# Loading the 64 leftover rows of each expert's Wd once, and filling the other partition half on ACT and DVE

**Trace summary.** One profiled execution on the slowest core, in us unless ns is written; L12 is line 12 of the kernel. 1 busy time (PEld: TensorE's weight loads), 2 busy tenths in 40 slices (PEclk: granted clock), 3 DMA queues, 4 the chain that ended last, 5 costly groups with the idle time before them and its releaser, 6 DMA issues.

```text
span 671.0 us, 14544 instructions
## 1 busy us (share of the span) xinstructions
PE 586.6 (87%) x5118; PEld 503.9 (75%) x5119; DVE 424.8 (63%) x837; ACT 277.8 (41%) x464; POOL 254.2 (38%) x212
## 2 busy tenths in 40 slices
PE   4899898989889897129999999999999999999870
PEld 3687584857576673119999999999999999999850
DVE  2645847576666736665867766767768777668410
ACT  1431222313131211206755565556756766656310
POOL 5000030220303031242465655645566665665330
PEclk9999998999899898658999999999999999999986
DMA  8703030412021000746999999898999999996654
GB/s 306 253 2 113 1 114 1 112 21 90 32 80 47 0 32 1 203 142 179 249 246 242 227 235 245 212 204 243 263 255 245 229 266 272 259 254 153 146 93 145
DMA packets 95193, 107.57 MB, mean 160 GB/s; under 512 B 26304, under 2 KB 60096, under 8 KB 95136
## 3 DMA queue, kind: packets, MB, share of 16 engines
q1 hardware_dynamic: 81280, 78.36, 40.4%
q0 software_dynamic: 13888, 28.88, 20.7%
HBM read 87.75 MB, written 21.55 MB: 163 GB/s over the span
## 4 chain that ended last, share of the span: by engine, by line
PE 55%; issue 22%; DMA 7%; POOL 6%; DVE 6%; ACT 1%; SPq 1%; POOLq 0%; DVEq 0%; ACTq 0%
PE pair L910 17%; PE bank L910 12%; PE bank L934 11%; POOL list_scratch L570 3%; PE tpair L682 3%; PE tpair L883 3%; PE bank L709 2%; DMA ctx_sb<-xn_scratch,idx 2%; DMA x_scratch<-ctx_sb,back 2%; PE bank L740 2%; PE tpair L884 1%; POOL x_scratch L607 1%; POOL rstd L519 1%; PE bank L732 1%; DMA x_in<-in_x_dram 1%
## 5 line engine op out<-in xcount | busy, mean ns | idle before, releaser
L607 POOL DMA_INDIRECT x_scratch<-ctx_sb,back x64 | 125.0, 1953 | 124.3 <-issue 52.5
L519 POOL TENSOR_TENSOR rstd<-vare,neghalf 128x1 f32<-128x1 f32 x24 | 13.6, 565 | 190.2 <-DVE vare L1156 189.9
L595 POOL DMA_INDIRECT ctx_sb<-xn_scratch,idx x64 | 72.0, 1126 | 34.7 <-issue 22.3
L910 PE MATMUL bank<-xT_hi,gu_hi 128*128 128x208 f32 x256 | 73.1, 286 | 0.0
L910 PE MATMUL bank<-xT_lo,gu_hi 128*128 128x208 f32 x256 | 71.6, 280 | 0.0
L910 PE MATMUL bank<-xT_hi,gu_lo 128*128 128x208 f32 x256 | 71.2, 278 | 0.0
L910 PE MATMUL pair<-xT_lo,cgu_hi 128*128 128x208 f32 x256 | 70.6, 276 | 0.0
L910 PE MATMUL pair<-xT_hi,cgu_lo 128*128 128x208 f32 x256 | 70.1, 274 | 0.0
L910 PE MATMUL pair<-xT_hi,cgu_hi 128*128 128x208 f32 x256 | 69.9, 273 | 0.0
L1401 DVE TENSOR_TENSOR dn_lo<-wvT,dn_hi 128x1024 fp32r<-128x1024 f32 x32 | 39.3, 1228 | 25.8 <-ACT cdn_hi L1096 17.3
L883 PE MATMUL tpair<-ident,ctx_sb 128*128 128x128 f32 x128 | 33.1, 320 | 20.8 <-DMA ctx_sb<-xn_scratch,idx 20.8
(11 more groups left out here) (218 smaller groups left out, 1559.4 us busy)
## 6 DMA issues: line engine op xcount, KB each, us to landing
wvT<-in_L_ffn_Wd_dram SPq DMA_DIRECT2D x33, 256.0 KB, 4.8
wvT<-in_L_ffn_Wd_dram SPq DMA_DIRECT2D x66, 128.0 KB, 5.4
ctx_sb<-in_ctx_dram SPq DMA_DIRECT2D x8, 1024.0 KB, 5.2
wqT<-in_L_ffn_Wg_dram SPq DMA_DIRECT2D x17, 384.0 KB, 5.2
wqT<-in_L_ffn_Wu_dram SPq DMA_DIRECT2D x17, 384.0 KB, 6.4
wkT<-in_L_ffn_Wg_dram SPq DMA_DIRECT2D x16, 384.0 KB, 5.0
wkT<-in_L_ffn_Wu_dram SPq DMA_DIRECT2D x16, 384.0 KB, 6.2
woT<-in_L_ffn_cWg_dram SPq DMA_DIRECT2D x17, 256.0 KB, 6.1
```

The lines of the kernel that those rows point to most:

```text
L519: nc.gpsimd.tensor_tensor(rstd[:, col:col + 1], vare[:, col:col + 1], neghalf[:, :], ALU.pow).then_inc(sig[f"{n}_rstd"], 1)
L595: return nc.gpsimd.indirect_dma_start(dst, None, xn_dram, bass.IndirectOffsetOnAxis(ap=at, axis=0))
L607: return nc.gpsimd.indirect_dma_start(acc_dram, bass.IndirectOffsetOnAxis(ap=at, axis=0), src, None, compute_op=ALU.add)
L910: last = nc.tensor.matmul(dst, lhsT(pw, c), xs[px][:, c, :], start=(c == 0 and n == 0), stop=(c == NC - 1 and n == 2))
```

**Starting point.**

| | before |
|---|---|
| median of 3 runs | 671.57 us (671.04 to 674.8) |
| profiled execution, its own time | 673.06 us |
| its span in the profile | 671.0 us |
| PE busy | 586.6 us (87%) |
| PEld busy | 503.9 us (75%) |
| DVE busy | 424.8 us (63%) |
| ACT busy | 277.8 us (41%) |
| POOL busy | 254.2 us (38%) |
| DMA moved | 107.57 MB |

**Task.**

```python
x = x + xattn(layernorm(x), ctx, mask)          # 16 x 64 tokens of width 512
x = x + attn(layernorm(x), w_q, w_k, w_v, w_o)
x = x + ffn(layernorm(x), gate_w, Wg, Wu, Wd, cWg, cWu, cWd)

# ffn: 32 experts, the 4 best for each token, inner width 192 (128 for the 16 small ones)
g = jnp.einsum('th,ehi->eti', x2d, Wg)
u = jnp.einsum('th,ehi->eti', x2d, Wu)
a = jax.nn.silu(g) * u * cw.T[:, :, None]
large = jnp.einsum('eti,eih->th', a, Wd)        # Wd[e] is 192 x 512 float32
small = the same with cWg, cWu, cWd, one for two experts
out = large + 0.05 * small
```

**Patch.** Of the three transfers that brought Wd of an expert, one is dropped: slab 1 is now loaded in partitions 64 to 127 only. `d_hi` becomes three copies where it was one (slab 0; slab 1 from its loaded half to the same half; slab 1 from that half to the other half), and `d_lo` likewise three subtractions. The waits on loads count two transfers for three. In `block_c` the matmul of slab 1 takes 64 rows.

```diff
             def load_d(x, dst, q):
                 w = Wd[bass.ds(x, 1)].rearrange("o i d -> (o i) d")
                 sp.dma_start(dst[:, 0, :], w[FI - P:FI, :]).then_inc(q, DMA)
-                for half in range(2):
-                    sp.dma_start(dst[half * F2:(half + 1) * F2, 1, :], w[0:F2, :]).then_inc(q, DMA)
+                sp.dma_start(dst[P - F2:P, 1, :], w[0:F2, :]).then_inc(q, DMA)
...
-                pe.wait_ge(sv["c_w_loaded"], (k + 1) * (8 * DMA))
+                pe.wait_ge(sv["c_w_loaded"], (k + 1) * (7 * DMA))
...
-                    last = nc.tensor.matmul(y_bank[0][:, :], act_a[:, j, 0:P], rhs, start=(j == 0), stop=(j == 2))
+                    rows = slice(F2 if j == 1 else 0, P)
+                    last = nc.tensor.matmul(y_bank[0][:, :], act_a[rows, j, 0:P], rhs[rows, :], start=(j == 0),
+                                            stop=(j == 2))
...
             def d_hi(x):
-                act.wait_ge(d_loaded[x.par], (x.half + 1) * (3 * DMA))
+                act.wait_ge(d_loaded[x.par], (x.half + 1) * (2 * DMA))
...
-                last = copy(dn[x.par][0][:, :, :], raw_d[x.par])
+                copy(dn[x.par][0][:, 0, :], raw_d[x.par][:, 0, :])
+                copy(dn[x.par][0][F2:P, 1, :], raw_d[x.par][F2:P, 1, :])
+                last = copy(dn[x.par][0][0:F2, 1, :], raw_d[x.par][F2:P, 1, :])
...
             def d_lo(x):
                 dve.wait_ge(sg["dhi_done"], x.e + 1 + CREDIT)
-                last = lo(dn[x.par], raw_d[x.par], lambda t: t[:, :, :])
+                hi, low = dn[x.par]
+                lo(dn[x.par], raw_d[x.par][:, 0, :], lambda t: t[:, 0, :])
+                for half in range(2):
+                    last = v.tensor_tensor(low[half * F2:(half + 1) * F2, 1, :], raw_d[x.par][F2:P, 1, :],
+                                           plain(hi[F2:P, 1, :]), ALU.subtract)
```

**Predicted.** The prediction took PE to set the pace in the expert stage; at the ends, +0.7 - 0.5 gave +0.2 us on 671.6, so 671.8 us, 8 times in 10 between 669.5 and 674.0.

**Effect.** Change in run time: +0.98%.

| | before | after |
|---|---|---|
| median | 672.71 us (670.54 to 675.09, 12 runs) | 679.61 us (676.6 to 683.18, 12 runs) |
| span of the profiled execution | 671.0 us | 677.7 us |
| DMA moved | 107.57 MB | 103.26 MB |
| DVE / ACT busy | 424.8 / 277.8 us | 448.3 / 304.9 us |
| PE busy | 586.6 us | 586.8 us |

The kernel became slower: ratio 1.0098, 95% interval 1.008 to 1.0117. PE does the same work and is busy as long as before, so look for the loss where PE waits or runs at a lower clock. The windows of the kernel after show where; the columns are those of the earlier trace rows: stretch, length, busy PE, PEld, DVE, ACT, POOL, granted clock, DMA share, GB/s.

What follows compares the result with a forecast made beforehand.

Steps and rivals of the forecast that it cites:

- the saved transfers buy nothing: Expert stage: 4.2 MB less, about 16 us of DMA time, buys nearly nothing because PE waits for no transfer there.
- The added work: Expert stage, each expert: three ACT copies for one add 0.8 us, three DVE subtractions for one add 0.8 us.
- The step that failed: Expert stage: only the down projection, one whole gate and up later, wants the results, so the delay is hidden.
- That PE, busy 60.00 of 60.00 us between 540 and 600 us, had nothing to lose to other engines: Expert stage, 540 to 600 us: PE sets the pace at full clock; DVE rises to about 50 us, ACT about 43.
- The strongest way to a slower kernel: Experts with few tokens: DVE ends later, PE waits 0.3 us in half of them, clock falls: 677 us; slower 0.09.
- The two ends: ACT's copy near 622 us adds 0.6 to 0.8 us; less load beside first gather and last addition saves up to 0.5.

**Why the prediction was wrong.**

The forecast was 671.8 us, between 669.5 and 674.0; the kernel took 679.61. The main cause of the slower time: on DVE the scaling of the previous expert's result stands behind the subtractions for Wd, and with the longer work ahead of it it came 1.3 to 2.7 us later after each gate and up (7.29 us for 5.37 in the step of expert 14). It releases POOL's additions, and behind these, in POOL's program, stand the gathers for a later expert. Where experts of at most 128 tokens follow one another, PE then waited for gathered rows: 3.4 us in three waits between 460 and 600 us, where it had waited 0.3 us, with the clock down after the longest. The stage from the second expert's first gate-and-up matmul to the last expert's took 6.3 us longer (320.4 us for 314.1), of +6.9 us in the median. With the loads as before and only the copies and subtractions made in three parts, the kernel took 681.87 us against 673.03, so the operations alone bring the loss. With all of the change, and only the scaling moved ahead of the subtractions, the stage took 314.4 us in two profiled executions, without those waits. The median was then 676.27 us against 673.03: somewhat more than half of the loss is gone.

- **That the saved transfers buy nothing** held. With the load reduced and the operations as before the kernel took 672.8 us against 673.03.
- **The added work** was sized rightly, for one expert: +0.81 us of copies on ACT, +0.85 us of subtractions on DVE, forecast at 0.8 each. In line they cost a little more. In the profile of the kernel before, an operation begins about 0.1 us ahead of the end of the one in front of it (a copy of 1.04 us at 460.52, the next at 461.45); ACT's three copies follow without that overlap. The Trainium skill, page ScalarE: Activation LUTs, section What ACT_TABLE_LOAD costs, prices an ACTIVATE with immediate scale and bias at 186 ns plus 0.833 ns for each column; the estimate from that, 613 ns at 512 columns, is what these copies took (613 ns on 128 partitions, 617 and 618 ns on 64). So half the partitions save nothing: the three copies pass 1.5 times the columns of the one of 1024, and took 1848 ns for its 1042.
- **The step that failed** is that the results are wanted only by the down projection, one gate and up later, so that the delay is hidden. It is true of the high and low parts of Wd themselves: between 460 and 600 us PE never waited for them. But it asked only who reads what the slower operations write, and not what stands behind them in the same engine's program. The scaling reads neither tile and came later all the same, and through it the gathers: the one that PE waited 1.95 us for was issued 13.4 us behind the gate and up of four experts earlier, where it was 11.5 before, 12.5 with the copies or the subtractions alone in three parts, and 8.6 with the scaling moved ahead. The Trainium skill, page TensorE: Matmul & The Clock Gate, section Architectural detail: the array is 16× 32×32, not 1× 128×128, says that ACT and DVE are strict FIFOs, and GpSimd one for each of its cores. The trace agrees for DVE: the scaling started right behind the subtractions, 6.5 us after the gate and up, and 0.7 us after it once it stood ahead of them in the program.
- **That PE, busy 60.00 of 60.00 us between 540 and 600 us, had nothing to lose to other engines** was read into one full stretch. It hides how little was left: in the 60 us ahead of it PE of the kernel before already waited 0.27 us for a gather, at 481.4 us. POOL's program alternates additions and gathers, so that a late addition makes the next gather late, and in a run of short experts (9.5 us each on PE, for 11.3) its lead was used up.
- **The strongest way to a slower kernel** named the short experts and the fall of the clock, and 677 us, which is not far off; but it had PE wait at the next gate and up for DVE's own results, 0.3 us in half of the experts, so the near number is luck. PE did wait once for DVE itself, 0.3 us near 320 us, for a multiplication. The waits that cost the time were three, for gathers, the longest 1.95 us; the matmuls behind that one took 8.11 us where they take 6.93, with the granted clock at 0.50, the lower of the levels 1.2 and 2.4 GHz, from 483.2 to 485.2 us.
- **The two ends**: ACT's copies lay on the last chain as forecast, with +0.6 to +0.8 us, but DVE's part was left out there. No further gate and up hides the delay of the last expert: PE waited for the low parts of its activations, which stand behind the subtractions on DVE, 3.5 us where it had waited 1.8. How much of it reaches the end can't be told. From the start of the last gate and up to the end the profiles gave 45.4 us before and 47.3 us after, and also 47.3 us with only the load reduced, where no operation was added.

What stays open: with the scaling moved ahead of the subtractions the median is still 0.4% above the kernel before, and the two executions profiled were each the fastest of their runs. Both still have the 3.5 us wait at the last down projection and a wait of 0.3 us for DVE's multiplication near 318 us, 2.0 us more than before together. That these are the rest isn't shown, nor that slower executions are free of the waits for gathers.

**What to carry to other kernels.**

Before lengthening an operation that is off the critical path, look at what stands behind it in its engine's program, not only at who reads its result: here it was a scaling that another engine's whole queue hung on. Look also at the last period of a loop, where no next one hides a delay (1.8 us of waiting became 3.5 here). An engine busy 60.00 of 60.00 us can still be a fraction of a microsecond from waiting; look for the smallest waits it already has (0.27 us here), in the stretch where its periods are shortest. And trading a transfer for operations is a loss where the transfers wait for no one and the operations stand ahead of something that others wait for.

**What the runs showed of the hardware.**

A wait of 1.95 us of PE cost more than itself: with the lower clock after it, the two steps from expert 16 to 18 took 24.5 us where they had taken 21.4, 3.1 us more for 1.7 us of added waiting. Not every wait did this: with only the operations changed, a wait of 1.50 us was followed by a granted clock of 1.00 and a gate and up of 6.93 us, and one of 1.45 us by 0.50 (from 551 to 552 us) and 8.57 us. POOL, idle for 5 us, still began its additions 1.0 us after the end of the scaling that released them, in the step of expert 14 of both kernels. A gather of one expert's rows, from its first issue to PE's start on it, took 9.4 us in the step where PE waited 1.95 us (472.79 to 482.20) and 9.6 us in the same step of the kernel before (471.76 to 481.40).
